# A cross attention and two local-attention layers on eight cores: row sums of the probabilities moved to VectorE, a token shift that writes both halves, a bound moved to GpSimd, and a prologue by row tiles

**Profile.** The page is one execution under the profiler, slowest core; times in us unless marked ns, Lnnn a source line. Parts: engine busy times, 40 slices in busy tenths (PEclk is TensorE's granted clock), DMA queues, the critical chain, the costliest instruction groups (busy, mean ns, idle before and its releaser), DMA issues.

```text
span 127.7 us, 2628 instructions; the slowest of 8 cores (125.0 to 127.7 us)
## 1 busy us (share of the span) xinstructions
PE 120.0 (94%) x966; PEld 102.8 (80%) x966; DVE 81.6 (64%) x203; ACT 66.8 (52%) x151; POOL 31.1 (24%) x61
## 2 busy tenths in 40 slices
PE   6979999999999999999997898999999889999990
PEld 6959999999999999999864475878873557778880
DVE  0400037498999989746179998655647998673542
ACT  3022563634775369335052869956258674955420
POOL 0350000000002007710058952110105677010100
PEclk9999988888988888999999999999999999999999
DMA  3799988799894219620000000000000000000000
GB/s 77 119 247 284 337 244 251 179 311 237 282 302 66 57 31 361 151 37 6 3 0 0 3 0 0 5 0 0 5 0 0 3 0 5 0 0 0 5 0 26
DMA packets 16660, 11.60 MB, mean 91 GB/s; under 512 B 5176, under 2 KB 15240, under 8 KB 16648
## 3 DMA queue, kind: packets, MB, share of 16 engines
q1 hardware_dynamic: 16216, 11.37, 32.9%
q10 hardware_dynamic: 432, 0.07, 0.3%
HBM read 11.35 MB, written 0.08 MB: 89 GB/s over the span
## 4 chain that ended last, share of the span: by engine, by line
PE 73%; DVE 10%; ACT 5%; DMA 5%; issue 4%; SPq 1%; DVEq 0%; ACTq 0%
PE psum L615 20%; PE psum L649 20%; DMA w<-in_L_xattn_Wq_dram 5%; PE psum L843 4%; PE psum L584 4%; PE psum L814 3%; PE psum L757 2%; PE psum L802 2%; PE psum L783 2%; PE psum L856 2%; ACT prob L988 2%; DVE far L1283 1%; PE psum L747 1%; PE psum L696 1%; DVE far L1249 1%
## 5 line engine op out<-in xcount | busy, mean ns | idle before, releaser
L615 PE MATMUL psum<-q_sb,near 128*128 128x128 f32 x204 | 26.0, 293 | 0.0
L615 PEld LDWEIGHTS psum<-q_sb,near 128*128 128x128 f32 x204 | 25.6, 209 | 0.0
L584 PE MATMUL psum<-idle 128*128 128x128 f32 x96 | 17.2, 322 | 1.0 <-DVE idle L1142 1.0
L584 PEld LDWEIGHTS psum<-idle 128*128 128x128 f32 x96 | 15.4, 232 | 3.1 <-issue 1.8
L649 PE MATMUL psum<-far,near 128*128 128x129 f32 x102 | 14.1, 308 | 0.0
L649 PEld LDWEIGHTS psum<-far,near 128*128 128x128 f32 x102 | 13.9, 223 | 0.0
L649 PE MATMUL psum<-far 128*128 128x129 f32 x102 | 12.0, 276 | 0.0
L649 PEld LDWEIGHTS psum<-far 128*128 128x128 f32 x102 | 11.8, 194 | 0.0
L910 ACT COPY near<-psum 128x1024 f32<-128x1024 f32 x6 | 6.1, 1012 | 7.3 <-PE psum L615 7.3
L1118 POOL TENSOR_TENSOR far<-far,minus_half 128x4 f32<-128x4 f32 x8 | 8.5, 1068 | 4.8 <-DVE far L1252 2.4
L917 ACT ACTIVATE near<-near 128x1024 f32<-128x1024 f32 (+1 forms) x7 | 6.9, 983 | 5.2 <-DVE near L1198 5.2
(11 more groups left out here) (193 smaller groups left out, 213.3 us busy)
## 6 DMA issues: line engine op xcount, KB each, us to landing
far<-in_ctx_dram SPq DMA_DIRECT2D x5, 640.0 KB, 10.4
near<-in_ctx_keys_dram SPq DMA_DIRECT2D x5, 512.0 KB, 11.7
wqkv_sb<-in_L_ffn_wqkv_dram SPq DMA_DIRECT2D x1, 1536.0 KB, 10.9
w_sb<-in_L_ffn_w_dram SPq DMA_DIRECT2D x1, 682.0 KB
near<-in_ctx_keys_dram SPq DMA_DIRECT2D x2, 256.0 KB, 7.8
wo_sb<-in_L_ffn_wo_dram SPq DMA_DIRECT2D x1, 512.0 KB, 7.5
rotl<-in_rot_tab_dram SPq DMA_DIRECT2D x2, 128.0 KB, 4.5
w_sb<-in_L_ffn_w_dram SPq DMA_DIRECT2D x4, 64.0 KB
```

What stands on the lines that cost most here:

```text
L584: pe.matmul(into[:, 0:P], idle[:, :], idle[:, :], start=True, stop=True)
L615: m = pe.matmul(psum[:, 2 * (i % 2) + s // 4, s % 4 * P:(s % 4 + 1) * P], keyT[:, tile * P:(tile + 1) * P], q_sb[:, j * P:(j + 1) * P], st ...
```

**Old kernel.**

| what | value |
|---|---|
| median of 3 runs | 129.43 us (128.43 to 131.15) |
| profiled execution: its time, its span on the slowest core | 129.52 us, 127.7 us |
| PE busy, whole span | 120.0 us, 94% |
| DVE, ACT, POOL busy | 81.6, 66.8, 31.1 us |
| 0 to 10.5 us (prologue): PE busy, granted clock | 8.59 us, 1.00 |
| 10.5 to 63.2 us (context): PE busy, granted clock | 52.70 us of 52.70, 0.89 |
| 63.2 to 75.0 us: PE, DVE, ACT busy | 10.65, 10.70, 5.74 us |
| 75.0 to 94.0 us: PE, DVE, ACT busy | 18.39, 12.55, 12.71 us |
| 94.0 to 105.0 us: PE, DVE, ACT busy | 10.24, 9.36, 8.20 us |
| 105.0 to 118.0 us: PE, DVE, ACT busy | 12.96, 8.54, 8.42 us |
| 118.0 to 127.7 us: PE, DVE, ACT busy | 6.46, 3.67, 2.61 us |
| share of the chain that ended last | PE 73%, DVE 10%, ACT 5%, DMA 5%; filler (L584) 4% |

**Computes.**

```python
def shift_token(t):                         # the second half of the channels comes from the token before
    t1, t2 = jnp.split(t, 2, axis=-1)
    t2 = jnp.pad(t2, ((0, 0), (1, 0), (0, 0)))[:, :-1]
    return jnp.concatenate([t1, t2], axis=-1)

def l2norm(t):
    return t / jnp.clip(jnp.linalg.norm(t, axis=-1, keepdims=True), 1e-12)

def _layer(x, wqkv, qs, ksc, wo, lg, lb, w1, b1, w2, b2):
    h = shift_token(x)
    q, k, v = jnp.split(h @ wqkv, 3, axis=-1)          # 8 heads of 64
    q = l2norm(q) * qs
    k = l2norm(k) * ksc
    q, k = rotary_xpos(q, k)
    o = local_attention(q, k, v)                       # windows of 64, own and past; softmax(8 q k), masked
    x = x + o @ wo
    h = layernorm(shift_token(x)) * lg + lb
    a, g = jnp.split(h @ w1 + b1, 2, axis=-1)          # 341 hidden each
    return x + (a * gelu(g)) @ w2 + b2

def _L0_xattn_ref(k, v, q, Wk, Wv, bv, Wq, bq, Wo, bo):
    kp, vp, qp = k @ Wk.T, v @ Wv.T + bv, q @ Wq.T + bq
    return softmax(qp @ kp.T / sqrt(128)) @ vp @ Wo.T + bo

# x: (1, 1024, 128); ctx_1024: (1, 6404, 128)
x = x + _L0_xattn_ref(ctx_1024, ctx_1024, _layernorm(x), Wk, Wv, bv, Wq, bq, Wo, bo)
y = _layernorm(x)
for l in range(2):
    y = _layer(y, wqkv[l], ...)
x = x + y
```

**Modification.**

- The exponentials of the layers no longer sum their rows (`accum_out`). VectorE sums a group of heads in one reduction ahead of the reciprocal.
- In the token shift of the feed-forward part TensorE also copies the left half into the bank (a multiply by the identity). Statistics and normalisation of a tile then are one instruction each instead of two.
- The lower bound 1e-24 on the queries' square sums (VectorE) becomes an upper bound 1e12 on their inverse root (GpSimd).
- In the prologue statistics, powers, normalisation, transposes, copies, the queries' multiply and their bias go one row tile at a time, and the scores of tile 0 wait only for its own queries. Wq is loaded from ScalarE's queue, bv from SyncE's.
- The order table AT is new throughout (a few rows of it stand below), and there are fewer filler multiplies.

```diff
...
-    c_score=((8.90, 12.46, 14.24, 16.02, 17.80, 19.58, 21.50,), (10.68, 22.76, 24.54, 26.46, 28.99, 30.77, 32.55,),),
+    c_score=((8.30, 11.86, 13.64, 15.42, 17.20, 18.98, 21.14,), (10.08, 22.16, 23.94, 25.86, 27.94, 29.72, 35.10,),),
...
-    turn_y=((52.83, 61.62,), (86.06, 90.55,),),
+    turn_y=((52.12, 61.39,), (85.01, 89.15,),),
...
-    exp0=((None, 72.59,), (None, 101.20,),),
+    exp0=((None, 71.37,), (None, 98.61,),),
...
-    rz0=((None, 75.41,), (None, 103.37,),),
+    rz0=((None, 74.29,), (None, 100.91,),),
...
-    past0=((None, 75.89,), (None, 104.50,),),
+    past0=((None, 75.39,), (None, 102.01,),),
...
-    stats=((77.59, 83.44,), (104.85, 111.57,),),
+    stats=((77.49, 82.57,), (105.92, 109.41,),),
...
-    norm_f=((79.80, 85.06,), (107.07, 113.19,),),
+    norm_f=((78.88, 83.96,), (107.31, 110.80,),),
...
-    add_f=((85.64, 89.90,), (117.23, 117.89,),),
+    add_f=((84.59, 88.50,), (114.55, 115.21,),),
...
-BUSY_AT = {("c_score", 1, 1): 2, ("c_out", 1, 0): 2, ("turn_y", 0, 1): 2, ("proj_k", 0, 1): 2, ("turn_q2", 0, 0): 2,
-    ("scores0", 0, 1): 2, ("feed", 0, 0): 2, ("turn_f", 0, 1): 1, ("gate", 0, 1): 1, ("scores2", 1, 0): 3,
-    ("turn_q0", 1, 1): 1, ("turn_p0", 1, 1): 1, ("turn_z0", 1, 1): 1, ("shift", 1, 1): 2, ("turn_f", 1, 1): 3,
-    ("gate", 1, 1): 2}
-BUSY_FIRST = [13, 0, 2, 4]
+BUSY_AT = {("c_score", 1, 1): 1, ("c_uturn", 1, 0): 2, ("c_out", 1, 0): 1, ("turn_y", 0, 1): 2, ("proj_k", 0, 1): 1,
+    ("scores0", 0, 1): 2, ("feed", 0, 0): 1, ("turn_y", 1, 0): 1, ("proj_k", 1, 1): 1, ("shift", 1, 1): 1,
+    ("turn_f", 1, 1): 1, ("gate", 1, 1): 2}
+BUSY_FIRST = [8, 2, 2, 2]
 
 
 def shape_constants(core, heads_dim, window):
@@ -403,7 +402,7 @@
         oT = [carve(t, INNER // P, P) for t in range(NT)]
         zT = [carve(t, INNER // P, P) for t in range(NT)]
         hn = [carve(t, D) for t in range(NT)]
-        fstats = [carve(t, 2, 6) for t in range(NT)]
+        fstats = [carve(t, 6) for t in range(NT)]
         fmv = [carve(t, 2) for t in range(NT)]
         frs = [carve(t, 1) for t in range(NT)]
         last = [carve(t, D) for t in range(NT)]
@@ -469,12 +468,12 @@
         def _(sp):
             sp.dma_start(x_sb[:, :, :], x_tok).then_inc(ld_x, 16)
             sp.dma_start(w4[:, 1, :], Wk).then_inc(ld_w, 16)
-            sp.dma_start(w4[:, 0, :], Wq).then_inc(ld_w, 16)
             for i, load in enumerate(key_loads):
                 c0, c1 = load[0] * P, min((load[-1] + 1) * P, NKEYS)
                 sp.dma_start(keyT[:, c0:c1], ctx_keys[:, c0:c1]).then_inc(ld_k[i], 16)
                 if c1 == NKEYS:
                     sp.dma_start(keyT[:, NKEYS:NK], ctx_keys[:, TAIL:P]).then_inc(ld_k[i], 16)
+            sp.dma_start(bvc[:, :], bv.rearrange("(p a) -> p a", a=1)).then_inc(ld_bv, 16)
             sp.dma_start(w4[:, 3, :], Wo).then_inc(ld_wvo, 16)
             sp.dma_start(w4[:, 2, :], Wv).then_inc(ld_wvo, 16)
             sp.dma_start(bob[:, :], bo.rearrange("(a d) -> a d", a=1).broadcast_to([P, D])).then_inc(ld_b, 16)
@@ -592,20 +591,22 @@
             pe.matmul(psum[:, 0, 0:1], w4[:, 1, :], bqc[:, :], start=True, stop=True).then_inc(pre_pe, 1)
             keep_busy(BUSY_FIRST[1], psum[:, 5, :])
             pe.wait_ge(ld_m, 16)
-            pe.wait_ge(xn_ready, 1)
             for t in range(NT):
-                m = pe.transpose(psum[:, 6, t * P:(t + 1) * P], y_sb[0][:, t, :], ident)
-            m.then_inc(x_turned, 1)
+                pe.wait_ge(xn_ready, t + 1)
+                pe.transpose(psum[:, 6 - 3 * t, 0:P], y_sb[0][:, t, :], ident).then_inc(x_turned, 1)
             keep_busy(BUSY_FIRST[2], psum[:, 5, :])
             pe.wait_ge(pre_act, 1)
-            pe.wait_ge(x_moved, 1)
-            pe.matmul(psum[:, 7, 0:NT * P], wqk, qT[:, :], start=True, stop=True).then_inc(q_made, 1)
+            for t in range(NT):
+                pe.wait_ge(x_moved, t + 1)
+                pe.matmul(psum[:, 7 - 5 * t, 0:P], wqk, qT[:, t * P:(t + 1) * P], start=True, stop=True).then_inc(q_made, 1)
             keep_busy(BUSY_FIRST[3], psum[:, 5, :])
             pe.wait_ge(q_ready, 1)
 
 
             def c_score(j, c):
                 i = chunk_no(j, c)
+                if j and c == 0:
+                    pe.wait_ge(q_ready, 2)
                 if i >= 2:
                     pe.wait_ge(kept, i - 1)
                 for s, tile in enumerate(chunks[c]):
@@ -822,11 +823,13 @@
                 if t:
                     pe.wait_ge(y1_ready, nth("add_o", l, 0))
                 r = q_rows(l, t)
-                m = pe.matmul(bank(t, 0)[r, 0:HD], (down if t else down_first)[r, r], y1[l][r, t, HD:D],
-                              start=True, stop=not t)
+
+                pe.matmul(bank(t, 0)[r, 0:HD], ident[r, r], y1[l][r, t, 0:HD], start=True, stop=True, skip_group_check=True)
+                m = pe.matmul(bank(t, 0)[r, HD:D], (down if t else down_first)[r, r], y1[l][r, t, HD:D],
+                              start=True, stop=not t, skip_group_check=True)
                 if t:
-                    m = pe.matmul(bank(t, 0)[:, 0:HD], edge[q_rows(l, 0), :], y1[l][q_rows(l, 0), t - 1, HD:D],
-                                  start=False, stop=True)
+                    m = pe.matmul(bank(t, 0)[:, HD:D], edge[q_rows(l, 0), :], y1[l][q_rows(l, 0), t - 1, HD:D],
+                                  start=False, stop=True, skip_group_check=True)
                 m.then_inc(shift_pe, 1)
 
             def turn_f(l, t):
@@ -881,19 +884,21 @@
 
         @block.scalar
         def _(act):
+            act.dma_start(w4[:, 0, :], Wq).then_inc(ld_w, 16)
+            act.dma_start(ident, mats[:, 0, :]).then_inc(ld_m, 16)
             act.dma_start(bqc[:, :], bq.rearrange("(p a) -> p a", a=1)).then_inc(ld_bq, 16)
-            act.dma_start(ident, mats[:, 0, :]).then_inc(ld_m, 16)
-            act.dma_start(bvc[:, :], bv.rearrange("(p a) -> p a", a=1)).then_inc(ld_bv, 16)
 
             act.wait_ge(pre_pe, 1)
             act.copy(wqk, psum[:, 4, 0:D]).then_inc(pre_act, 1)
-            act.wait_ge(x_turned, 1)
-            act.copy(qT[:, :], psum[:, 6, 0:NT * P]).then_inc(x_moved, 1)
             act.wait_ge(pre_pe, 2)
             act.copy(bqk, psum[:, 0, 0:1]).then_inc(pre_act, 1)
+            for t in range(NT):
+                act.wait_ge(x_turned, t + 1)
+                act.copy(qT[:, t * P:(t + 1) * P], psum[:, 6 - 3 * t, 0:P]).then_inc(x_moved, 1)
             act.wait_ge(pre_act, 2)
-            act.wait_ge(q_made, 1)
-            act.activation(q_sb[:, :], psum[:, 7, 0:NT * P], ACT.Identity, bias=bqk).then_inc(q_ready, 1)
+            for t in range(NT):
+                act.wait_ge(q_made, t + 1)
+                act.activation(q_sb[:, t * P:(t + 1) * P], psum[:, 7 - 5 * t, 0:P], ACT.Identity, bias=bqk).then_inc(q_ready, 1)
 
             def w_copy(a, b):
                 act.wait_ge(wo_turned, 1)
@@ -987,8 +992,7 @@
                         hd = heads_in(g)[0] + e
                         m = act.activation(prob[t][:, hd, (t + 1) * P - w:(t + 1) * P],
                                            score_bank(g, e % 2)[:, (e // 2) * w:(e // 2 + 1) * w],
-                                           ACT.Exp, bias=nb[t][:, hd:hd + 1], scale=rinv[t][:, 0, hd:hd + 1],
-                                           accum_out=z[t][:, hd:hd + 1])
+                                           ACT.Exp, bias=nb[t][:, hd:hd + 1], scale=rinv[t][:, 0, hd:hd + 1])
                     m.then_inc(p_ready[g], 1)
                 return step
 
@@ -1057,8 +1061,9 @@
                 pool.tensor_tensor(rstd[:, ts, 0], rstd[:, ts, 0], minus_half[:, ts], ALU.pow).then_inc(rstd_ready, 1)
 
             link(pool.memset(minus_half[:, :], -0.5))
-            powers(0, slice(0, NT))
-            pool.wait_ge(rstd_ready, 1)
+            for t in range(NT):
+                powers(t, slice(t, t + 1))
+            pool.wait_ge(rstd_ready, NT)
             pool.memset(vals[:, KT, 0:D + 1], 0.0).then_inc(vals_set, 1)
             pool.memset(vals[:, 0:KT, D:D + 1], 1.0).then_inc(vals_set, 1)
             pool.wait_ge(vals_set, 2)
@@ -1097,7 +1102,7 @@
                     scale_table(l, k)
 
             def c_pow(j, b):
-                powers(1 + j, slice(j, j + 1))
+                powers(NT + j, slice(j, j + 1))
 
             def sin_k(g):
                 def step(l, t):
@@ -1115,7 +1120,12 @@
                     def step(l, t):
                         pool.wait_ge(summed, nth_of(f"sum_{name}", g, l, t))
                         hs = columns(l, t, g, k)
-                        pool.tensor_tensor(rinv[t][:, k, hs], ss[t][:, k, hs], minus_half[:, hs], ALU.pow).then_inc(made, 1)
+                        m = pool.tensor_tensor(rinv[t][:, k, hs], ss[t][:, k, hs], minus_half[:, hs], ALU.pow)
+                        if k == 0:
+
+                            link(m)
+                            m = pool.tensor_scalar(rinv[t][:, k, hs], rinv[t][:, k, hs], 1e12, None, ALU.min)
+                        m.then_inc(made, 1)
```

(103 more changed lines are left out.)

183 lines of the change are left out of this document (58 added, 125 removed).

**Predicted.** TensorE was taken to bound the context attention, alternating VectorE, ScalarE and TensorE chains the layers. 0.9 + 1.2 - 0.7 + 1.0 + 0.4 = 2.8, less 0.4 for reordering: 129.4 - 2.4 = 127.0 us, range 124.9 to 129.4.

**After the run.** The kernel now needs 4.1% more time.

The kernel after takes 134.02 us (133.78 to 134.56, 4 runs) against 130.29 us for the kernel before (128.43 to 134.86, 4 runs). By the undisturbed executions alone (medians of 134.24 and 128.93 us) the ratio is 1.041, with a 95% interval of 1.021 to 1.062: slower, and above the range of the prediction. The profiled execution took 134.56 us; its slowest core (core 6) has a span of 132.8 us, against 127.7 us before.

A forecast was written before the change was run, and what follows sets the result against it.

The forecast's parts named there:

- The step on the prologue: Prologue: with Wq leaving at once on another queue, scores start about 0.9 us sooner; the first keys may then be the limit.
- The step on filler: Behind the context, 54 filler passes (9.0 us) become 30; most fill waits that stay, so 0.4 us comes back.
- The step on the row sums: Layers: exponentials without the accumulator read gain 1.2 us in all; VectorE's longer reductions are charged 0.7 us.
- The step on the shift: Feed-forward token shift: one statistics and one normalisation fewer per tile, 0.35 us on each of three exposed tiles, 1.0 in all.
- The rival in the prediction: VectorE's reductions enter both layers' path (3 us) and less filler drops the clock in places: 130.5 us; slower given 0.07.
- The expected 1.5 us of the layers: Layers: 1.2 us gained on exponentials, 0.7 lost to VectorE's reductions, 1.0 gained on the shift.

**Why the prediction was wrong.**

**The main cause.** The forecast was 127.0 us from 129.4; the kernel got slower by 4.1%, to 134.0 us. The cause is one late load. The bias bq, 512 bytes, became the third load on ScalarE's queue. It landed late, and TensorE's program has its multiply ahead of everything else in the prologue: in the profiled core TensorE waited for it until 9.11 us with the weights ready at 4.62. With this one load moved to the front, and nothing else changed, the scores started at 8.89 us on average instead of 12.61. That kernel ran on another chip and was not timed beside the kernel after, but with the filler of the last tile put back in both, the one with bq first took 137.74 us and the one with bq third 142.67 us on the same chip, a slower one than that of the result. The new places of the loads alone made the old kernel 2.2 us slower there (142.25 us against 140.08).

**The step on the prologue** said that the scores would start 0.9 us sooner, since Wq leaves at once, and named the first keys as the next limit. They started 3.2 us later. The step followed only the load that had been last, Wq, and didn't ask which load would be last when that one was gone. The profile before had the answer: on the slowest core bv, third on the same queue, took 6.0 us to land, where bq in first place took 3.0. After the change bq took 7.4 us in third place on the slowest core, 5.4 to 8.3 over the eight. The Trainium skill (DMA: Bandwidth & Descriptors, "Issuing engines are not separate DMA queues") says that loads issued by different engines run on the same 16 DMA engines and interleave; the trace fits it, as bq on ScalarE's queue was slow while SyncE's keys were under way and the DMA engines were 77% busy (5.5 to 9.1 us), but no run separates the two. How much of bq's 7.4 us is due to the keys and how much to its place on its own queue was not tried.

**The half clock was the second half of this loss.** From bq's multiply to the first score it took 2.54 us on average before and 4.36 us after. In the profiled core TensorE had had no multiply for 3.7 us, and it was then granted 0.50. All eight cores worked at the pace of half clock there (one of them for most of the stretch), but only three of them had seen full clock and lost it. On the other five it had not risen yet; they had waited 1.4 to 2.9 us for bq. In the kernel before it had risen by 6.9 us on every core. The late bq needed a partner for this: the filler multiplies that open TensorE's program went from 13 to 8. On one chip, with bq's multiply at 6.9 to 8.3 us in both, the stretch from it to the first score took 2.5 to 2.6 us in the old kernel with the new places of the loads (13 multiplies) and 3.3 to 4.0 in the kernel after with more filler at its end (8 multiplies). With bq first, 8 were enough on most cores, and where TensorE waited for nothing the same stretch took 2.6 to 2.7 us, so the work by row tiles isn't the reason. The first chunk of scores was kept 2.59 us after its start on average instead of 1.99. So 3.2 us late at the scores is 1.4 us from the multiply with bq, which started later, and 1.8 us from the chain behind it; another 0.6 us fell to the first chunk. The Trainium skill (TensorE: Matmul & The Clock Gate, "Part 1: The HAM clock gate") puts the clock of an array that has been idle at half, 1.2 GHz; the trace agrees, 0.50 from 9.1 to 13.5 us on the slowest core.

**The step on filler** gave 0.4 us back for fewer passes and mentioned a falling clock only as part of its strongest rival. In the layers the granted clock stayed at 1.00 up to the last tile. There it fell to 0.51 on the profiled core, and the last gate and up multiplies took 2.84 us instead of 1.57. The stretch from there to the end grew by 1.2 us on average. With two filler multiplies again ahead of the last tile's shift and three ahead of its turn they took 1.57 us on all ten cores that had full clock in the layers. On cores at 0.81 the same filler prevented the fall on most, not all, and gained nothing on average. The filler of the last tile did lie beside a wait that stays, as the prediction had it, but what it bought was the clock of the multiplies behind that wait.

**The step on the row sums** was right in mechanism, and its net was a little small: it had 1.2 us gained and 0.7 lost, 0.5 net. Putting the sums back into the exponentials made the layers 0.64 us longer at full clock, and about 0.9 if the pause below, which went away with it, is set aside. An exponential became 0.09 us shorter (0.1 forecast), a reduction of 768 columns took 0.95 us (1.0 forecast). How much of the two terms lies on the path was not taken apart.

**The step on the shift** forecast a gain of 1.0 us. There was none: with the old shift of the right half put back, the layers were 0.33 us shorter at full clock. Of this 0.28 us is the pause below, so the change by itself is worth about nothing: 0.23 us gained in layer 0, 0.11 and 0.17 lost at the two tiles of the last layer. On cores at 0.81 layer 0 alone lost 0.40 us by it. The step took the two statistics and the two normalisations as one chain. The statistics of the left half lay beside TensorE's shift and cost nothing. The two normalisations in flight together took 0.56 us, against 0.41 for the wide one, so only 0.15 us came off. A multiply of about 0.2 us went in ahead. From the sum on VectorE to the turn the last tile took 3.49 us with the wide shift and 3.32 with the old one.

**A pause that no step named.** In the last layer VectorE pauses for 0.28 us on every core of the kernel after, with no wait that the profile shows; the kernel before has no such pause, nor has the kernel with the sums put back or the one with the old shift. TensorE's timeline carries it to the end. What it comes from is open. Both of these kernels look 0.28 us quicker for it than what was put back in them makes them.

**The rival in the prediction** had VectorE's reductions in the path of the layers and, with less filler, a clock that falls in places; 130.5 us. Its second half came about, in the prologue and at the last tile. Its first half did not: from the second tile's turn in layer 0 to the last gate and up multiplies the kernel was 1.2 us shorter than before (52.7 us against 53.95). The expected 1.5 us of the layers were nearly there. Of the 1.2 us measured the sums are about 0.9, the shift -0.05 and the pause -0.28; the other 0.65 us, from the order, the bound on Pool and the filler, were not taken apart.

**What stays open.** The context part was 1.4 us longer on average, of which 0.6 are the first chunk. At full clock the old order needs 53.75 us for this part and the new one 53.96 on its quickest core, which is 0.2; other cores at full clock with the new order took up to 54.5 us, and why is open. The rest is about what the clock took: it was at 0.81 for 26.7 us of this part on average before and for 29.8 after, and 3.1 us at 0.81 instead of 1.00 are an estimated 0.6 us, as TensorE is never idle there. Whether the change made the clock stay low for longer, or the execution did, one profile of each kernel can't tell.

**What to carry to other kernels.**

When a change takes away the load that a prologue waited for, list every other load that the same program position needs, with its place on its queue and the landing time of a load that stood in that place before; put the small ones that the first instructions need in front. Place a wait for a small operand behind the work that doesn't need it: here the first transpose of x, whose input was ready at about 5.5 us, stood behind bq's multiply until 10.55.

Count filler by the clock of what follows it, not by the wait that it fills. And before two small instructions are merged into one, look whether the first of them ran while another engine made the input of the second. When an edit is taken back to price it, compare the two timelines step by step and not only at their ends: here 0.28 us of either difference was a pause that went away with either edit.

**What the runs showed of the hardware.**

A load of 512 bytes took 2.2 to 3.2 us from issue to landing in first place on ScalarE's queue and 4.4 to 8.6 us in third place, with SyncE's loads of 256 and 512 KB under way. A load of 64 KB (ident) took 2.3 to 4.0 us in second place and 3.4 to 6.5 in third. It differed between cores: bq's multiply started at 7.1 to 10.1 us in one execution of the kernel after, and the spans of its cores ran from 128.1 to 132.8 us.

The granted clock differed by chip for the same program: 0.89 to 0.93 in the context part and 1.00 in the layers on the chip of the first profile; 0.81 from some 13 to 22 us on, to the end, on most cores of the other chips, where the layers of one kernel took 58.0 us instead of the 52.8 of its cores at full clock. The Trainium skill (TensorE: Matmul & The Clock Gate, "Part 1: The HAM clock gate") tells of a peak-current limit that takes the whole die to 13/16 of the clock when three or more of its cores run dense multiplies. 13/16 is 0.81, as the rows have it. That it takes the whole die they do not bear out: here two cores of a die stayed at 1.00 while the other two had 0.81 (means of 0.997, 0.984, 0.835 and 0.834 over one execution), and the measurement decides.
